# A first stage in two groups of eight batches in place of four groups of four, written out without loops

### What is the reference?

```python
x = x + L0(_gn(x))                       # graph convolution with attention
x = x + L1(_gn(x))                       # mixture of experts
# _gn: mean and variance over groups of 8 nodes x 256 values, then (v - m) / sqrt(s + eps)
# L0, first stage, per batch:
lhs = einsum('bnft,n->btf', x, U1) @ U2
rhs = einsum('f,bnft->bnt', U3, x)
prod = einsum('btn,bns->bts', lhs, rhs)                       # 16 x 16 per batch
E = softmax(einsum('kj,bij->bik', V_e, sigmoid(prod + b_e)), axis=1)
x_tat = einsum('bnfj,bjt->bnft', x, E)
lhs2 = einsum('bnft,t->bnf', x_tat, W1) @ W2                  # E enters later through E @ W1 and E
...
# L0, second stage, per batch: spatial attention S (256 x 256), Chebyshev products, a 1x3 convolution, layer norm
# L1: router, then the experts on gathered rows, then the combination
```

### Which lines change?

The first stage has two groups of eight batches, and its loops are written out. The four loads of x are all issued at once, each with a semaphore of its own, and `stats` waits for the load that holds the next four batches. The buffers xn, st6, mv and the small tiles hold eight batches; xn is rewritten batch by batch, each after its turn and its product of the first group. VectorE interleaves the statistics of the second group with the normalisation chain of the first (`along=(second,)`); the chain of the second group comes after `factors` of the first; `attend` of the first group is interleaved with `normalise_x` of the second. In `factors` the two reductions over 16 partitions become one over 48 for four batches, with a copy of the second part. ScalarE alternates normalising with copying. The constants are built on GpSimd, and TensorE and VectorE wait for them only before the second stage.

```diff
-GB = 4
+GB = 8
 GROUPS = B // GB
+LOADS = 4
+PAIRS = GB // 2
...
-            for g in range(GROUPS):
-                if g >= 2:
-                    sp.wait_ge(ld_x[g % 2], 16 * (g // 2))
-                    sp.sem_inc(x_in, 1)
-                sp.dma_start(xs[:, g * GB:(g + 1) * GB], x_v[:, g * GB:(g + 1) * GB]).then_inc(ld_x[g % 2], 16)
...
+            n = B // LOADS
+            for g in range(LOADS):
+                sp.dma_start(xs[:, g * n:(g + 1) * n], x_v[:, g * n:(g + 1) * n]).then_inc(ld_x[g], 16)
...
-            pe.wait_ge(consts_ready, 1)
+            pe.wait_ge(ld_c, 32)
...
             def through_u(g, jj):
 
-                pe.wait_ge(a_ca, g + START)
+                u = PAIRS * g + jj
+                if u >= 2:
+                    pe.wait_ge(a_um, u - 1)
                 for c in range(C):
-                    last = mm(bank[3 + jj][0:48, :], sm("uu")[:, c * 48:(c + 1) * 48], xn[:, 2 * jj:2 * jj + 2, c],
+                    last = mm(bank[3 + jj % 2][0:48, :], sm("uu")[:, c * 48:(c + 1) * 48], xn[:, 2 * jj:2 * jj + 2, c],
                               start=(c == 0), stop=(c == C - 1))
                 last.then_inc(a_uq, 1)
 
+            def pair(g, jj):
+                turn_x(g, 2 * jj)
+                turn_x(g, 2 * jj + 1)
+                through_u(g, jj)
...
             norm_mean(0)
             norm_var(0)
-            for j in range(GB):
-                turn_x(0, j)
-            with pe.Fori(0, GROUPS - 1) as g:
-                through_u(g, 0)
-                norm_mean(g + 1)
-                through_u(g, 1)
-                norm_var(g + 1)
-                temporal_product(g)
-                turn_x(g + 1, 0)
-                temporal_logits(g)
-                turn_x(g + 1, 1)
-                turn_x(g + 1, 2)
-                turn_attention(g)
-                turn_x(g + 1, 3)
-                spread(g)
...
+            for jj in range(PAIRS):
+                pair(0, jj)
+            norm_mean(1)
+            norm_var(1)
+            temporal_product(0)
+            pair(1, 0)
+            temporal_logits(0)
+            pair(1, 1)
+            turn_attention(0)
+            turn_x(1, 4)
+            turn_x(1, 5)
+            spread(0)
+            through_u(1, 2)
+            pair(1, 3)
+            temporal_product(1)
+            temporal_logits(1)
+            turn_attention(1)
+            spread(1)
...
+            pe.wait_ge(consts_ready, 1)
             pe.wait_ge(ld_w, 48)
             pe.wait_ge(a_gh, GROUPS)
             schedule(pe, turn)
...
-            def normalise_x(g):
-                act.wait_ge(a_nb, g + 1)
-                if not isinstance(g, int):
-                    act.wait_ge(a_uq, 2 * g)
-                for j in range(GB):
-                    nc.scalar.activation(
...
+            def normalise_x(g, j):
+
+                if j == 0:
+                    act.wait_ge(a_nb, g + 1)
+                if g:
+                    act.wait_ge(a_tr, GB * (g - 1) + (j + 1 + START))
+                    act.wait_ge(a_uq, PAIRS * (g - 1) + (j // 2 + 1))
+                nc.scalar.activation(
...
+            def normalise_and_copy(g, first, end):
+
+                for j in range(first, end):
+                    if j < GB:
+                        normalise_x(g, j)
+                    if j >= 2:
+                        copy_x(g, j - 2)
+
+            normalise_and_copy(0, 0, GB + 2)
+            normalise_and_copy(1, 0, 4)
+            temporal_tanh(0)
+            normalise_and_copy(1, 4, 6)
+            temporal_exp(0)
+            normalise_and_copy(1, 6, GB + 2)
+            temporal_tanh(1)
+            temporal_exp(1)
...
+            G = nc.gpsimd
...
+            for k in range(K):
+                G.tensor_tensor(thetabd[:, k], over_t(sm("theta")[:, k * 16:(k + 1) * 16]), blk3(16), ALU.mult
+                                ).then_inc(wkp, 1)
+            G.tensor_tensor(rwbd[:], over_t(sm("rw")), blk3(16), ALU.mult).then_inc(wkp, 1)
+            G.tensor_copy(tri[:], cs(TRI, P)).then_inc(wkp, 1)
+            G.tensor_copy(one[:], cs(ONE, P)).then_inc(wkp, 1)
...
+            pool.sem_inc(consts_ready, 1)
...
             def stats(g):
 
                 step = Steps(dve, a_w, g, 1)
-                dve.wait_ge(x_in, g + 1)
-                for j in range(GC - 1):
-                    V.bn_stats(st6[:, j], xs[:, GB * g + j // C, j % C])
-                    yield
-                yield from step.then(V.bn_stats(st6[:, GC - 1], xs[:, GB * g + GB - 1, C - 1]))
+                for j in range(GC):
+                    if j % 8 == 0:
+                        dve.wait_ge(ld_x[(GC * g + j) // 8], 16)
+                    ins = V.bn_stats(st6[:, j], xs[:, GB * g + j // C, j % C])
+                    if j < GC - 1:
+                        yield
+                yield from step.then(ins)
...
             def factors(g, step):
 
-                for jj in range(GB // 2):
-                    dve.wait_ge(a_uq, 2 * g + (jj + 1))
-                    yield from step.then(V.tensor_tensor(uq[0:48, jj * 2 * T:(jj + 1) * 2 * T],
-                                                         bank[3 + jj][0:48, :].rearrange("p (j f) -> p j f", f=F),
-                                                         mask, ALU.mult))
                 flat = lambda a: a.rearrange("p b t -> p (b t)")
-                V.tensor_reduce(flat(ca[0:T, 0]), uq[0:T], AX, ALU.add)
-                yield
-                V.tensor_reduce(flat(ca[0:T, 1]), uq[32:32 + T], AX, ALU.add).then_inc(a_ca, 1)
+                half = GB // 2
+                for jj in range(PAIRS):
+                    dve.wait_ge(a_uq, PAIRS * g + (jj + 1))
+                    V.tensor_tensor(uq[0:48, jj * 2 * T:(jj + 1) * 2 * T],
+                                    bank[3 + jj % 2][0:48, :].rearrange("p (j f) -> p j f", f=F),
+                                    mask, ALU.mult).then_inc(a_um, 1)
+                    yield
+                    if jj % 2 == 1:
+                        w = jj // 2
+                        dve.wait_ge(a_um, PAIRS * g + (jj + 1))
+                        if g and w == 0:
+                            dve.wait_ge(a_pr, g)
+                        yield from step.then(V.tensor_reduce(flat(ca[0:48, 0, w * half:(w + 1) * half]),
+                                                             uq[0:48, w * half * T:(w + 1) * half * T], AX, ALU.add))
+                V.tensor_copy(flat(ca[0:T, 1]), flat(ca[32:32 + T, 0])).then_inc(a_ca, 1)
                 yield
...
-            run(stats(0))
-            run(norm(0))
-            normalise_x(0)
-            run(stats(1))
-            with dve.Fori(0, GROUPS - 2) as g:
-                group(g, True, True)
-            group(GROUPS - 2, True, False)
-            group(GROUPS - 1, False, False)
+            steps = [Steps(dve, a_v, g, 9) for g in range(GROUPS)]
+            second = stats(1)
+            run(stats(0))
+            weave(norm(0), along=(second,))
+            run(normalise_x(0))
+            weave(factors(0, steps[0]), along=(second,))
+            run(second)
+            run(norm(1))
+            dve.wait_ge(zeros_ready, 1)
+            first = attend(0, steps[0])
+            weave(normalise_x(1), along=(first,))
+            later = factors(1, steps[1])
+            weave(first, along=(later,))
+            run(later)
+            run(attend(1, steps[1]))
...
+            dve.wait_ge(consts_ready, 1)
             dve.wait_ge(ld_w, 48)
             schedule(dve, turn)
```

More of the change, by code:

```diff
@@ L232, in build @@
         ld_c = sem("ld_c"); ld_w = sem("ld_w"); ld_m = sem("ld_m")
-        ld_x = [sem(f"ld_x{i}") for i in range(2)]
-        x_in = sem("x_in")
-        wk = sem("wk"); wkp = sem("wkp"); consts_ready = sem("consts_ready"); zeros_ready = sem("zeros_ready")
+        ld_x = [sem(f"ld_x{i}") for i in range(LOADS)]
+        wkp = sem("wkp"); consts_ready = sem("consts_ready"); zeros_ready = sem("zeros_ready")
         a_v = sem("a_v"); a_hv = sem("a_hv"); a_w = sem("a_w")
@@ L239, in build @@
         a_xnv = sem("a_xnv"); a_xna = sem("a_xna"); a_tr = sem("a_tr"); a_xT = sem("a_xT"); a_uq = sem("a_uq")
-        a_ca = sem("a_ca"); a_pr = sem("a_pr"); a_pb = sem("a_pb"); a_th = sem("a_th")
+        a_um = sem("a_um"); a_ca = sem("a_ca"); a_pr = sem("a_pr"); a_pb = sem("a_pb"); a_th = sem("a_th")
         a_er = sem("a_er"); a_es = sem("a_es"); a_ex = sem("a_ex"); a_et = sem("a_et"); a_ej = sem("a_ej")
@@ L282, in _ @@
             sp.dma_start(sml[:], small).then_inc(ld_c, 16)
-            for g in range(GROUPS):
-                if g >= 2:
-                    sp.wait_ge(ld_x[g % 2], 16 * (g // 2))
-                    sp.sem_inc(x_in, 1)
-                sp.dma_start(xs[:, g * GB:(g + 1) * GB], x_v[:, g * GB:(g + 1) * GB]).then_inc(ld_x[g % 2], 16)
-            for g in range(GROUPS - 2, GROUPS):
-                sp.wait_ge(ld_x[g % 2], 16 * (g // 2 + 1))
-                sp.sem_inc(x_in, 1)
+            n = B // LOADS
```

(76 more changed lines are left out.)

### What does the profiler show before the change?

The page is one execution under the profiler, slowest core; times in us unless marked ns, Lnnn a source line. Parts: engine busy times, 40 slices in busy tenths (PEclk is TensorE's granted clock), DMA queues, the critical chain, the costliest instruction groups (busy, mean ns, idle before and its releaser), DMA issues. The chain is left out here.

```text
span 748.2 us, 13145 instructions
## 1 busy us (share of the span) xinstructions
PE 587.2 (78%) x2520; PEld 372.1 (50%) x2521; DVE 429.4 (57%) x1895; ACT 251.6 (34%) x626; POOL 208.3 (28%) x267
## 2 busy tenths in 40 slices
PE   0556669999999999999983328999999999999343
PEld 0333337766666666666661114555555555555222
DVE  6666423778989888888888633232332333232255
ACT  0312224454545444444422102232232322232232
POOL 1000000114333333333455321333333333333100
PEclk9866659999999999999995559999999999999655
DMA  8900000000000000000000141222222222221496
GB/s 262 401 8 0 0 1 1 0 1 30 30 29 28 28 28 28 28 28 28 28 30 29 57 107 57 71 78 71 77 73 80 70 77 76 75 80 54 136 306 231
DMA packets 36439, 52.82 MB, mean 71 GB/s; under 512 B 4669, under 2 KB 31552, under 8 KB 36160
## 3 DMA queue, kind: packets, MB, share of 16 engines
q1 hardware_dynamic: 24960, 30.99, 13.2%
q0 software_dynamic: 6528, 16.86, 6.5%
q10 hardware_dynamic: 4928, 4.72, 1.9%
HBM read 30.32 MB, written 23.27 MB: 72 GB/s over the span
## 5 line engine op out<-in xcount | busy, mean ns | idle before, releaser
L612 PE MATMUL bank<-w,xT 128*128 x288 | 139.2, 606 | 14.9 <-DVE xT L1406 12.4
L1395 DVE COPY xT<-bank 128x256 f32<-128x256 f32 x72 | 30.6, 425 | 165.6 <-PE bank L600 163.6
L935 POOL DMA_INDIRECT yrows<-xT,dest x72 | 70.4, 978 | 169.4 <-ACT xT L821 163.1
L492 PE MATMUL bank<-work 128*128 128x256 f32 x384 | 94.5, 389 | 0.0
L904 POOL DMA_INDIRECT xrows<-xtok,slot x64 | 64.1, 1001 | 82.2 <-DVEq L1292 67.5
L892 POOL TENSOR_TENSOR yg<-work,sml 128x512 f32<-128x512 f32 x16 | 18.0, 1125 | 223.7 <-DVE work L1202 223.7
L627 PE MATMUL bank<-w,xT 128*128 x288 | 76.4, 388 | 1.3 <-ACT xT L826 1.3
L612 PEld LDWEIGHTS bank<-w,xT 128*128 128x128 f32 x288 | 49.5, 192 | 54.8 <-issue 54.8
L492 PEld LDWEIGHTS bank<-work 128*128 128x128 f32 x384 | 71.3, 193 | 9.3 <-issue 0.8
L815 ACT ACTIVATE xT<-bank 128x256 f32<-128x256 f32 x72 | 27.7, 385 | 113.8 <-PE bank L612 113.8
L627 PEld LDWEIGHTS bank<-w,xT 128*128 128x128 f32 x288 | 49.0, 190 | 9.4 <-issue 5.7
(11 more groups left out here) (205 smaller groups left out, 1061.0 us busy)
## 6 DMA issues: line engine op xcount, KB each, us to landing
xT<-xrows SPq DMA_DIRECT2D x72, 129.0 KB
xT<-yrows SPq DMA_DIRECT2D x32, 256.0 KB, 4.0
xs<-x_in SPq DMA_DIRECT2D x4, 1024.0 KB, 6.4
w<-w13t_in SPq DMA_DIRECT2D x1, 4096.0 KB, 15.2
out<-xT ACTq DMA_DIRECT2D x16, 256.0 KB, 3.8
w<-w2t_in SPq DMA_DIRECT2D x1, 2048.0 KB, 19.4
yrows<-xT,dest POOLq DMA_INDIRECT x72, 2.4
xrows<-xtok,slot POOLq DMA_INDIRECT x64
```

Source lines behind the costliest of these rows:

```text
L492: last = mm(bank[6][:, h * N:(h + 1) * N], z[:, p, c, k, h], A[:, p, c, k], start=(c == 0 and k == 0), stop=(c == C - 1 and k == K - 1))
L612: last = mm(bank[2 + q][:, :], xc[:, q, c], w13[:, e, c].rearrange("p w n -> p (w n)"), start=(c == 0), stop=(c == C - 1))
L935: pool.indirect_dma_start(yrows, bass.IndirectOffsetOnAxis(ap=dest[:, q], axis=0), yo[:, q], None, bounds_check=2 * TOKENS - 1, oob_is_err ...
L1395: V.tensor_copy(xc[:, q].rearrange("p c k -> p (c k)"), bank[q][:, 0:C * P]).then_inc(c_xc, 1)
```

### How fast was the old version?

| | |
|---|---|
| time, median of 3 runs (lowest to highest) | 752.15 us (751.39 to 752.87) |
| span of the profiled execution, first to last instruction | 748.2 us |
| TensorE, VectorE, ScalarE, GpSimd busy in it | 587.2, 429.4, 251.6, 208.3 us |
| first VectorE instruction, after waiting for the small constants | at 4.67 us |
| 18.4 to 98.6 us: TensorE busy, VectorE busy, ScalarE busy, granted clock | 46.7, 47.2, 20.2 us, 0.72 |
| 98.6 to 430 us: the same | 284.8, 262.6, 140.0 us, 0.92 |

### Did it help?

The edit saved 2.9% of the run time.

The changed kernel takes 729.48 us (median of 4 runs, 727.32 to 731.68) beside 751.77 us before (750.63 to 752.87): a ratio of 0.9707, with a 95% interval of 0.9675 to 0.974. The prediction was 738 us in a range of 732 to 745 us.

The account below looks back on a forecast made before the run. The first stage was taken as bound by latency, not an engine. Chain to 25 us, pairs and mask to 45, exposed chain to 50, spliced pairs to 73.5, end at 84.5, 14 us earlier: 738 us, between 732 and 745 us.

Parts of the forecast that it names:

- two batches at 4.4 us in every pair: First stage, TensorE: 1.94 us of turning plus 1.92 to 3.00 us of product through U, say 4.4 us.
- The second group with its splices: First stage: second group's pairs, 17.5 us, spliced with first group's attention, 3 us work and 3 us waits; from 50 to 73.5 us.
- The first chain: First group's normalisation: about 5 us from 15.8 us, stretched by 16 second-group statistics at 0.3 us, ending near 25 us.
- The exposed chain of the second group: First stage: the second group's normalisation chain, not hidden, 5 us, from 45 to 50 us.
- the two steps from the last product to the factors: Mask, reduction and copy after each group's pairs: from 42.5 to 45 us in the first, another 2.3 us in the second.
- the last chain: End of the first stage: 7.4 us before, 8.5 us at double width, ending at about 84.5 us.
- The constants: Front of the first stage: VectorE built them until the first statistics at 10.02 us; taken off the front.
- The other side: Strongest way to a slower kernel: low clock, stalled turns and slowed statistics; stage ends at 100.5 us; slower with chance 0.03.
- The slow outcome of 754 us: Kernel time if TensorE stays at the low clock (+8 us), spliced waits stall turns (+4 us), statistics slow (+4 us).
- GpSimd's building: Front of the first stage, part of the slow case: building the constants on GpSimd slows the statistics, +4 us.

### Why was the prediction wrong?

The prediction was 738 us, in a range of 732 to 745 us; the kernel takes 729.48 us, a ratio of 0.9707 (0.9675 to 0.974). The side and the place were right: the gain is in the first stage alone, and the rest kept its length within 1.3 us. The stage was forecast to end 14 us earlier, at 84.5 us; it ended 22.2 us earlier, at 76.6 us.

**The main cause.** Groups of eight in place of four make most of the gain, in two parts. With all the rest of the change but four groups of four, the first stage ended at 94.1 us, 17.5 us later than with groups of eight, and the kernel took 751.03 us, the same as before within its interval. With spare products on TensorE, which nobody reads and which kept its clock up, four groups ended the stage at 83.4 us and two groups at 74.1 us. So at a kept-up clock two rounds are 9.3 us shorter than four: the chain of hand-offs is walked twice and not four times, and a group of eight takes less than two groups of four. (The kernels with two groups also order their steps in another way, so the 9.3 us belong to both together.) From its first turn to the next group's, a group of four took 16.4 to 20.4 us before, and the last one 22.3 us to the end of the stage; the groups of eight took 20.9 and 30.3 us after. The other 8.2 us are TensorE's clock, since the low clock cost 10.7 us with four groups and 2.5 us with two. With four groups the granted clock fell to 0.50 in every round (0.50 from 35 to 40, 55 to 60 and 75 to 80 us); with two it was 1.00 through the first group's long burst (30 to 40 us) and 0.50 from 45 to 50 us, at the start of the second. The rest of the change makes 4.7 us of the first stage.

**The step that failed: two batches at 4.4 us in every pair.** The prediction priced a pair of batches at 1.94 us of turns and 1.92 to 3.00 us of product. The 1.94 us was a price at the low clock, of its two levels (1.2 and 2.4 GHz, granted 0.5 and 1.0); at the full clock the turns of two batches take 1.09 us. After, the first pair took 4.9 us and the next three 2.9 us each, with a product of 3.07 us and then of 1.92 us. Four pairs were to take 17.5 us from the end of the first chain on. They took 13.6 us in the first group, and with the 1.6 us between the end of the chain and the first turn, for which the forecast had no term, 15.2 us. The Trainium skill, "TensorE: Matmul & The Clock Gate", Part 1, says that the slow clock is the default state and that activity releases it; this trace agrees, as the price falls within the first burst. The prediction named the clock only as a risk, and not as part of the gain.

**The second group with its splices.** Its pairs, with the first group's attention between them, were to take 23.5 us (17.5 and two times 3); they took 21.1 us, from 45.3 to 66.5 us. The same price at the low clock stands in this term: its turns and products took 15.6 us, with the first pair and one later product still at the low clock.

**The first chain.** It was to end near 25 us, since 16 statistics at 0.3 us, 4.8 us, would stretch it; it ended at 23.8 us. The mechanism was right, with 0.41 us for a link with a statistic beside 0.21 us without, but the stretch was 3.0 us: with the statistics put behind the first normalisation the chain took 4.3 us in place of 7.3 us. The kernel then took 724.44 us: this interleaving isn't what made the change faster.

**The small terms.** The exposed chain of the second group took 4.1 us (5 forecast), the two steps from the last product to the factors 2.2 us each (2.5 and 2.3 forecast), the last chain 7.7 us (8.5 forecast). The 8.5 us were scaled from 7.4 us before, which hold a reduction of 1.21 us that the 2.3 us ahead of them (mask, reduction and copy) count too; without it the last chain took 6.2 us before.

Together the terms came out 8.1 us short of 84.5 us, at 76.4 us: 4.7 us in the two stretches with the pairs, 1.2 us in the first chain, 0.9 us in the exposed one, 0.8 us in the last one, and the rest in the small steps and in rounding.

**The constants.** The prediction booked them as taken off the front, and gave them no price of their own, since the loads bound the front; that held, as VectorE waited for loads there (8.77 and 11.78 us). With the constants back on VectorE and the program shifted by 53 small instructions the kernel took 727.94 us, the same as the change within the interval.

**The other side.** The slow outcome of 754 us needed TensorE to stay at the low clock; the clock rose within the first pair of the first burst instead. It also needed GpSimd's building to slow the statistics; eight of them took 2.71 us beside it, 0.34 us each, as before.

What stays open is how the 4.7 us of the rest divide between loads, constants, merged reduction and loops, as no run took them one by one. With four groups and the rest of the change the first turn started 1.5 us earlier than before (17.92 and 19.38 us), which leaves 3.2 us to the rounds.

### What carries over to other kernels?

A stage in which every engine is busy for less than 60% and which is a chain of hand-offs can be shortened by walking the chain fewer times with wider steps: a small step of the normalisation on 16 columns takes what one on 8 took (0.17 us), and one of the attention on 128 columns 0.28 us in place of 0.21 us on 64. Price TensorE's work at both clock levels, from rows at each, before adding it up; where a change makes its bursts longer, the lower price is the likelier one, and where bursts stay short, products that nobody reads can hold the clock. With four groups thirteen of them a round took 10.7 us off the stage; five a round took nothing off it (94.2 us). Work interleaved with the links of a chain on the critical path lengthens it (7.3 us in place of 4.3 us here); put it where the engine waits.

### What was unexpected?

The place of a loop in an engine's program can cost more than the work that was moved. With the constants put back on VectorE the loop of the second stage stood elsewhere in VectorE's program, and at four of its jumps back VectorE sat for up to 3.4 us with nothing to wait for, 13.3 us in all, the kernel at 741.19 us; 53 small instructions ahead of it took this away, 727.94 us. A queue that moves instructions took 34 packets and 0.28 MB in the kernel of 741.19 us, and 15 packets and 0.12 MB with the shift. The Trainium skill, "Runtime: NRT & Kernel Launch", Instruction fetch mechanics, says that a taken branch whose target isn't in the current window of instructions stalls until the page is fetched. The waits at the jumps, the extra packets and the end of both with the shift agree with that. Such a shift can lie in every edit that adds or removes instructions ahead of a loop, so a single edit's time is to be read by stages before it is believed.

The later stages vary too, for a reason that stays open: with four groups and no edit in the second stage's own steps, it took 335.9 us in one trace beside 331.2 us before and 331.3 us after, and ten runs of that kernel spread over 9.2 us.
